# Making the rounding constant of the weights on ScalarE, loading tables and q/k weights first, in a new order

**Trace summary.** How to read it: one execution, slowest core, us unless ns; L and a number is a source line. 1 busy time by engine, 2 the same in 40 slices (tenths; PEclk the granted TensorE clock), 3 DMA queues, 4 the chain that set the end, 5 groups by cost and what they waited for, 6 DMA issues and landing times.

```text
span 142.4 us, 2260 instructions; the slowest of 8 cores (136.5 to 142.4 us)
## 1 busy us (share of the span) xinstructions
PE 103.3 (73%) x700; PEld 52.7 (37%) x704; DVE 117.6 (83%) x271; ACT 76.4 (54%) x148; POOL 80.5 (57%) x73
## 2 busy tenths in 40 slices
PE   0091721962899774998899999999899966647652
PEld 0180601831355221343544475543444442313330
DVE  5636997994387999999999999999969695999921
ACT  4005440453347765468777878896879835323130
POOL 7602179469973679276919868339168726246000
PEclk9999555598556999779999999999999999985555
DMA  5899944427543083330733120000000001010011
GB/s 90 200 296 239 357 188 62 78 37 150 119 134 96 2 163 70 100 115 6 157 76 102 39 86 0 0 6 5 3 0 2 5 0 37 0 37 0 2 37 37
DMA packets 12787, 11.15 MB, mean 78 GB/s; under 512 B 1371, under 2 KB 11099, under 8 KB 12775
## 3 DMA queue, kind: packets, MB, share of 16 engines
q1 hardware_dynamic: 11879, 10.62, 29.0%
q10 hardware_dynamic: 896, 0.39, 1.7%
HBM read 7.21 MB, written 2.88 MB: 71 GB/s over the span
## 4 chain that ended last, share of the span: by engine, by line
PE 33%; DVE 30%; ACT 9%; issue 9%; DMA 6%; POOL 5%; ACTq 4%; SPq 1%; POOLq 0%; DVEq 0%
DVE nm L854 11%; PE ps L560 6%; PE ps L546 6%; DMA tables_sb<-in_tables 6%; PE ps L572 5%; PE ps L588 5%; ACTq L433 3%; DVE w_raw L398 3%; ACT probs L718 2%; PE ps L648 2%; PE ps L631 2%; DVE hg L963 1%; POOL qk_rest L1178 1%; PE ps L666 1%; ACT tanh_sb L795 1%
## 5 line engine op out<-in xcount | busy, mean ns | idle before, releaser
L854 DVE TENSOR_REDUCE nm<-ps 128x2 f32<-128x512 f32 x64 | 41.4, 681 | 5.8 <-PE ps L546 5.5
L718 ACT ACTIVATE probs<-ps 128x512 f32<-128x512 f32 x64 | 35.7, 596 | 10.3 <-PE ps L560 9.5
L546 PE MATMUL ps<-k_stack,q_stack 96*128 96x256 bf16 x128 | 26.3, 300 | 10.6 <-DMA k_stack<-parts_sb 5.6
L560 PE MATMUL ps<-q_stack,k_stack 99*128 99x512 bf16 x64 | 23.3, 407 | 0.9 <-DMA q_stack<-nm_t 0.5
L546 PEld LDWEIGHTS ps<-k_stack,q_stack 96*128 96x128 bf16 x128 | 10.3, 104 | 26.5 <-DVE nm L854 10.8
L572 PE MATMUL ps<-probs,v_sb 128*32 128x256 f32 x256 | 19.2, 403 | 0.2 <-ACT o_sb L724 0.2
L1197 POOL TENSOR_TENSOR w_r<-w_raw,w_quanta 128x1024 bf16<-128x1024 f32 x6 | 12.8, 2128 | 5.7 <-DVE w_raw L398 5.7
L1202 POOL TENSOR_TENSOR w_q<-w_r,w_pow 128x1024 bf16<-128x1024 bf16 x6 | 12.2, 2037 | 4.0 <-DVE w_r L1060 4.0
L588 PE MATMUL ps<-xn,w_attn_sb 128*128 128x256 f32 x16 | 8.3, 622 | 6.5 <-POOL xn L1143 6.5
L404 POOL TENSOR_TENSOR y<-inter,inv 128x512 f32<-128x512 f32 x6 | 6.4, 1065 | 11.2 <-DVE inv L986 11.2
L1188 POOL TENSOR_TENSOR w_raw<-w_raw,w_inv 128x1024 f32<-128x1024 f32 x6 | 11.5, 1909 | 0.3 <-DVE w_inv L1044 0.3
(11 more groups left out here) (96 smaller groups left out, 204.2 us busy)
## 6 DMA issues: line engine op xcount, KB each, us to landing
parts_scratch<-parts_sb SPq DMA_DIRECT2D x12, 192.0 KB, 3.5
q_stack<-parts_scratch SPq DMA_DIRECT2D x12, 96.0 KB
k_stack<-parts_scratch SPq DMA_DIRECT2D x6, 192.0 KB
w_raw<-in_w_gate SPq DMA_DIRECT2D x2, 512.0 KB, 8.1
w_raw<-in_w_up SPq DMA_DIRECT2D x2, 512.0 KB, 10.6
w_raw<-in_w_down SPq DMA_DIRECT2D x2, 512.0 KB, 7.0
x_in<-in_x SPq DMA_DIRECT2D x4, 128.0 KB, 7.6
c_in<-in_ctx SPq DMA_DIRECT2D x4, 128.0 KB, 7.0
```

What stands on the lines that cost most here:

```text
L546: mm = nc.tensor.matmul(ps[:, S_BANK + hh, qt * T:(qt + 1) * T], q_stack[0:STACK_ROWS, slot, hh, tile, qt * P:(qt + 1) * P], k_stack[0:STA ...
L560: nc.tensor.matmul(ps[:, T_BANK + kt, :], k_stack[0:SHIFT_ROWS, slot, tile, kt * P:(kt + 1) * P], q_stack[0:SHIFT_ROWS, slot, :, tile, :], ...
L718: nc.scalar.activation(probs[:, (n // 4) % 2, (n // 2) % 2, n % 2, :], ps[:, T_BANK + n % 2, :], ACT.Exp, scale=HD ** -0.5).then_inc(s_exp, 1)
L854: nc.vector.tensor_reduce(nm[:, b, NM.index("maximum"), at:at + NQ], ps[:, S_BANK + n % 2, :].rearrange("p (q k) -> p q k", q=NQ), AX.X, A ...
```

**Starting point.**

| | before |
|---|---|
| time, median of 3 runs | 144.14 us |
| profiled execution: its own time | 144.3 us |
| profiled execution: span of the slowest core | 142.4 us |
| spans of the 8 cores | 136.5 to 142.4 us |
| busy PE / DVE / ACT / POOL | 103.3 / 117.6 / 76.4 / 80.5 us |
| chain that ended last, by engine | PE 33%, DVE 30%, ACT 9%, issue 9%, DMA 6%, POOL 5% |

**Reference program.**

```python
def _quantize_elem(x, ebits, mfrac, max_norm):
    ax = jnp.abs(x)
    priv = jnp.floor(jnp.log2(jnp.where(ax == 0, 1.0, ax)))
    min_exp = float(-2 ** (ebits - 1) + 2)
    priv = jnp.maximum(priv, min_exp)
    scale = jnp.exp2(priv - mfrac)
    q = jnp.round(x / scale) * scale
    return jnp.clip(q, -max_norm, max_norm)
...
def _q_act(x):  return _quantize_mx(x, 2, 3.0, 2.0, 7.5)     # per block of 32
def _q_w(w):    return _quantize_mx(w, 2, 1.0, 2.0, 6.0)
def _mx_linear(x, w):
    return jnp.einsum('bsh,oh->bso', _q_act(x), _q_w(w))
...
# x, ctx: (64, 64, 256) float32; 8 heads of 8 channels; w_gate, w_up (1024, 256); w_down (256, 1024)
x = x + xattn(layernorm(x), ctx)      # q, k, v = 1x1 projections + bias, rope on q and k, softmax(q k / sqrt(8)) v, projection
h = layernorm(x)
inter = silu(_mx_linear(h, w_gate)) * _mx_linear(h, w_up)
x = x + _mx_linear(inter, w_down)
```

**Modification.** ScalarE makes the absolute value of the scaled weights times 2^22 from the upper halves of their words (`weight_anchor`), and VectorE applies a floor to it in one pass; before, VectorE cut out the exponent bits in one pass and applied floor and factor in another. The q and k weights are loaded apart from the v and output weights, and the tables ahead of the first weight chunk. All steps of the order are new; the rows of `AT` below are those of the start and of the weights.

```diff
--- before.py
+++ after.py
@@ -54,7 +54,6 @@
 BLOCK = 32
 EPS = 1e-5
 EXPONENT = 0x7F800000
-EXPONENT_16 = 0x7F80
 ONE_OVER = float(254 << 23)
 ACT_ONE_OVER = float((254 - 4) << 23)
 
@@ -63,111 +62,112 @@
 ACT_UNIT = 16.0
 INTER_UNIT = ACT_UNIT ** 3 / 2.0
 
-W_STEP = 0.25
-W_ROUND = 1.5 * 2.0 ** 22
+W_ROUND = 2.0 ** 22
+W_FLOOR = 0.25 * 1.5 * W_ROUND
 W_CLIP = 1.5
 CHUNK = FF * T // P // 2
 CHUNKS = 6
 
 
 AT = {
-    "parts_out": (35, 72, 115),
+    "parts_out": (38, 63, 110),
-    "stacks": (21, 27, 50, 52, 90, 98, 132, 153),
+    "stacks": (18, 27, 52, 54, 80, 103, 130, 151),
-    "project_qk": (4, 5, 13, 15, 30, 34, 43, 57),
+    "project_qk": (3, 4, 13, 15, 31, 34, 53, 58),
-    "project_v": (3, 29, 122, 169),
+    "project_v": (18, 20, 127, 173),
-    "evacuate_qk": (5, 6, 16, 19, 33, 44, 51, 75),
+    "evacuate_qk": (4, 5, 17, 18, 34, 40, 58, 68),
-    "first_tiles": (21, 34),
+    "first_tiles": (20, 36),
-    "high": (14, 27, 57, 98),
+    "high": (13, 31, 51, 80),
-    "middle": (20, 32, 65, 107),
+    "middle": (15, 35, 59, 100),
-    "evacuate_v": (7, 43, 124, 171),
+    "evacuate_v": (19, 42, 131, 175),
-    "ln1_stats": (0, 7, 22, 23),
+    "ln1_stats": (0, 6, 20, 22),
-    "ln1_moments": (1, 8, 24, 25),
+    "ln1_moments": (1, 8, 23, 24),
-    "ln1_scales": (2, 10, 26, 34),
+    "ln1_scales": (2, 9, 27, 28),
-    "w_add": (32, 79, 109, 131, 171, 198),
+    "w_add": (40, 80, 121, 142, 171, 196),
-    "w_round": (27, 29, 52, 65, 66, 96, 97, 106, 127, 128, 130, 155, 156, 166, 191, 193, 195, 238),
+    "w_round": (34, 55, 78, 89, 118, 138, 139, 161, 162, 186, 187, 236),
+    "w_anchor": (32, 75, 88, 127, 153, 172),
-    "normalise_x": (3, 12, 28, 42),
+    "normalise_x": (3, 11, 30, 40),
-    "rest": (30, 61, 103),
+    "rest": (32, 53, 96),
-    "low": (33, 68, 113),
+    "low": (37, 60, 105),
-    "w_scaled": (21, 43, 72, 115, 142, 184),
+    "w_scaled": (31, 34, 63, 100, 112, 121),
-    "w_subtract": (37, 86, 120, 135, 174, 215),
+    "w_subtract": (48, 82, 130, 146, 177, 200),
-    "w_quant": (57, 98, 149, 156, 209, 246),
+    "w_quant": (56, 90, 154, 163, 211, 245),
-    "w_amax": (5, 13, 19, 20, 28, 58),
+    "w_amax": (5, 18, 19, 29, 58, 59),
-    "w_power": (9, 21, 36, 85, 86, 135),
+    "w_power": (7, 21, 26, 62, 94, 109),
-    "w_inverse": (12, 37, 41, 103, 107, 182),
+    "w_inverse": (12, 25, 53, 95, 111, 119),
-    "first_rotation": (6, 11, 14, 15, 16, 17, 18),
+    "first_rotation": (10, 11, 13, 14, 15, 16, 17),
-    "rope": (18, 20, 22, 49, 51, 52, 76, 79, 92),
+    "rope": (18, 19, 21, 38, 42, 46, 68, 71, 75),
-    "ln1_rstd": (2, 11, 27, 35),
+    "ln1_rstd": (2, 10, 29, 36),
...
 }
-STEPS = 315
+STEPS = 312
 VECTOR_INNER = (2 * PAIRS - 2, 2 * PAIRS - 1)
 POOL_ADDS = ()
 
@@ -209,7 +209,7 @@
         up_t = sb("up_t", [P, NH, FF], BF16)
         down_t = sb("down_t", [P, 8, T], BF16)
         w_raw = sb("w_raw", [P, 3, 2 * CHUNK])
-        w_quanta = sb("w_quanta", [P, 2, CHUNK], BF16)
+        w_anchor = sb("w_anchor", [P, 2, CHUNK], BF16)
         w_r = sb("w_r", [P, 2, CHUNK], BF16)
         w_q = sb("w_q", [P, 3, 2 * CHUNK], BF16)
         w_am = sb("w_am", [P, 3, 2 * CHUNK // BLOCK])
@@ -281,7 +281,8 @@
         s_one = sem("ones_tile_set")
         s_ones = sem("max_rows_ones_set")
         s_clear = sem("q_stacks_cleared")
-        s_wattn = sem("attention_weights_loaded")
+        s_wqk = sem("q_and_k_weights_loaded")
+        s_wvo = sem("v_and_output_weights_loaded")
         s_tables = sem("tables_loaded")
         s_ident = sem("ident_ready")
         s_wraw = [sem(f"w_raw_loaded{c}") for c in range(CHUNKS)]
@@ -289,7 +290,7 @@
         s_wpow = sem("w_power")
         s_winv = sem("w_inv_ready")
         s_wy = sem("w_scaled")
-        s_we = sem("w_exponent")
+        s_wa = sem("w_magnitude")
         s_wc = sem("w_round_const")
         s_wt = sem("w_rounded_up")
         s_wt_v = sem("w_rounded_up_by_vector")
@@ -395,7 +396,7 @@
 
             eng.wait_ge(s_wc, c + 1)
             y = chunk(w_raw, c)
-            ops.tensor_tensor(y, y, w_quanta[:, c % 2, :], ALU.add).then_inc(done, 1)
+            ops.tensor_tensor(y, y, w_anchor[:, c % 2, :], ALU.add).then_inc(done, 1)
 
 
         def inner_scale(eng, ops, done, p, n):
@@ -488,10 +489,11 @@
                 sp.dma_start(out_pairs[p], out_sb[:, p % 2, :]).then_inc(s_sto[p % 2], 16)
 
             load_x(0)
-            sp.dma_start(w_attn_sb[:, :, :], w_attn).then_inc(s_wattn, 16)
+            sp.dma_start(w_attn_sb[:, 0:4, :], w_attn[:, 0:4, :]).then_inc(s_wqk, 16)
             load_ctx(0)
+            sp.dma_start(tables_sb[:, :], tables).then_inc(s_tables, 16)
             load_weight_chunk(0)
-            sp.dma_start(tables_sb[:, :], tables).then_inc(s_tables, 16)
+            sp.dma_start(w_attn_sb[:, 4:6, :], w_attn[:, 4:6, :]).then_inc(s_wvo, 16)
             load_x(1)
             load_ctx(1)
             for c in range(1, 4):
@@ -579,7 +581,7 @@
             def project_qk(p, half):
 
                 if p == 0:
-                    pe.wait_ge(s_wattn, 16)
+                    pe.wait_ge(s_wqk, 16)
                 pe.wait_ge(s_xn, p + 1)
                 pe.wait_ge(s_cin[p], 16)
                 take(M0 + half, frees=(s_qke, 4 * p + 2 * half + 2))
@@ -590,7 +592,7 @@
 
             def project_v(p):
                 if p == 0:
-                    pe.wait_ge(s_wattn, 16)
+                    pe.wait_ge(s_wvo, 16)
                 pe.wait_ge(s_cin[p], 16)
                 take(M2, frees=(s_v, p + 1))
                 for kt in range(NQ):
@@ -795,6 +797,13 @@
                 nc.scalar.activation(tanh_sb[:, n, :], ps[:, M0, :], ACT.Tanh,
                                      scale=ACT_UNIT / 2.0).then_inc(s_tanh, 1)
 
+            def weight_anchor(c):
+
+                act.wait_ge(s_wy, c + 1)
+                wait(act, s_wr, c - 1)
+                nc.scalar.activation(w_anchor[:, c % 2, :], chunk(w_raw, c).bitcast(BF16)[:, 1::2], ACT.Abs,
+                                     scale=W_ROUND).then_inc(s_wa, 1)
+
             def evacuate_weights(k, h):
                 act.wait_ge(s_wtr, 2 * k + h + 1)
                 dst = (gate_t, up_t)[k][:, h, :] if k < 2 else down_t[:, :, h * P:(h + 1) * P]
@@ -829,6 +838,8 @@
                     gate(i // 2, i % 2)
                 for i in due(step, "evacuate_iq"):
                     evacuate_iq(i // 2, i % 2)
+                for c in due(step, "w_anchor"):
+                    weight_anchor(c)
                 for i in due(step, "evacuate_weights"):
                     evacuate_weights(i // 2, i % 2)
 
@@ -1046,15 +1057,10 @@
 
             def weight_round(c, stage):
 
-                y, quanta, r = chunk(w_raw, c), w_quanta[:, c % 2, :], w_r[:, c % 2, :]
+                anchor, r = w_anchor[:, c % 2, :], w_r[:, c % 2, :]
                 if stage == 0:
-                    dve.wait_ge(s_wy, c + 1)
-                    wait(dve, s_wr, c - 1)
-                    nc.vector.tensor_scalar(quanta.bitcast(I16), y.bitcast(I16)[:, 1::2], EXPONENT_16, None,
-                                            ALU.bitwise_and).then_inc(s_we, 1)
-                elif stage == 1:
-                    dve.wait_ge(s_we, c + 1)
-                    nc.vector.tensor_scalar(quanta, quanta, W_STEP, W_ROUND, ALU.max, ALU.mult).then_inc(s_wc, 1)
+                    dve.wait_ge(s_wa, c + 1)
+                    nc.vector.tensor_scalar(anchor, anchor, W_FLOOR, None, ALU.max).then_inc(s_wc, 1)
                 else:
                     dve.wait_ge(s_wr, c + 1)
                     nc.vector.tensor_scalar(r, r, W_CLIP, -W_CLIP, ALU.min, ALU.max).then_inc(s_wclip, 1)
@@ -1128,7 +1134,7 @@
                     if c not in POOL_ADDS:
                         weight_add(dve, nc.vector, s_wt_v, c)
                 for i in due(step, "w_round"):
-                    weight_round(i // 3, i % 3)
+                    weight_round(i // 2, i % 2)
 
 
         @block.gpsimd
@@ -1194,7 +1200,7 @@
                 else:
                     pool.wait_ge(s_wt_v, c + 1)
                 wait(pool, s_wq, c - 1)
-                nc.gpsimd.tensor_tensor(w_r[:, c % 2, :], chunk(w_raw, c), w_quanta[:, c % 2, :], ALU.subtract
+                nc.gpsimd.tensor_tensor(w_r[:, c % 2, :], chunk(w_raw, c), w_anchor[:, c % 2, :], ALU.subtract
                                         ).then_inc(s_wr, 1)
 
             def weight_quantised(c):
```

More of the change, by code:

```diff
@@ L73 @@
 AT = {
-    "parts_out": (35, 72, 115),
-    "stacks": (21, 27, 50, 52, 90, 98, 132, 153),
-    "load_max": (48, 71, 99, 124, 147, 168, 198, 226),
-    "store": (270, 289, 312, 314),
+    "parts_out": (38, 63, 110),
+    "stacks": (18, 27, 52, 54, 80, 103, 130, 151),
+    "load_max": (51, 75, 88, 122, 142, 165, 199, 222),
+    "store": (267, 288, 309, 311),
     "scores_t": (
[3 rows of a table removed]
[3 rows of a table added]
     ),
     "scores": (
[3 rows of a table removed]
[3 rows of a table added]
     ),
     "pv": (
```

(93 more changed lines are left out.)

**Effect.** The kernel now needs 3.0% less time.

The kernel after takes 139.94 us (median of 4 runs, 138.84 to 140.34) against 144.22 us before (4 runs): a ratio of 0.970, 95% interval 0.965 to 0.975. The profiled execution took 140.0 us, with a span of 137.3 us on its slowest core. The eight cores lie between 135.9 and 137.3 us; before they lay between 136.5 and 142.4 us. The middle of the eight went from 139.6 to 136.55 us, so in these two executions 3.05 us of the 5.1 us between the slowest cores are common to the cores, and the rest is that none of them lags any more. Times are medians of all executions, but the ratios leave out those in which a die ran slower at a lower granted clock, so a ratio need not be the exact quotient of two times.

The account below looks back on a forecast made before the run. Bounds: a chain of single steps to 24.4 us, VectorE from 50 to 65, VectorE and TensorE to 110, then dependencies. Sum: 144.1 - 2.5 (start) - 2 (VectorE) + 0.5 (ScalarE) - 1 (order) = 139.1 us, range 135.8 to 143.0.

Parts of the forecast that it names:

- The parts of the first pair complete at 17 us: Start: with earlier tables and an uninterrupted first rotation, the first pair's parts complete at 17 us instead of 20.35, 3.3 us earlier.
- 2.5 us of that reach the scores: Start: of the 3.3 us gained on the first pair's parts, 2.5 us should survive to the first scores.
- 5.2 us off VectorE, worth 2 us: Weight chunks: VectorE loses six 861 ns passes, 5.2 us; counted as 2 us because TensorE allows little beyond 65 us.
- 1.1 us for each of ScalarE's passes, charged 0.5 us: Weight chunks: ScalarE gains six passes of 1,024 elements, estimated at 1.1 us each; 0.5 us charged to the total.
- The new order, 1 us: Order of steps: 1 us in favour, since the fourth pair's normalisation now precedes the first chunk's subtraction.
- The way to end slower: ScalarE's 1.1 us passes delay exponentials, TensorE pauses and stays longer at the 0.68 clock: 146.5 us; chance of slower 0.08.

**Why the prediction was right, and where it was not.**

The kernel was predicted at 139.1 us and took 139.94 us, 4.3 us less than before. The sum came within 0.9 us by luck in part: 2.5 us of it came from a start that gained nothing, and the two other gains did not hold as separate terms.

- **Main cause.** The gain comes from two parts together: the first pass over the raw weights leaves VectorE for ScalarE, and the new order gives that hand-over room. Putting VectorE's two passes back in the new order takes 147.15 us, 7.2 us more than the kernel after. Moving the pass in the old order, at the steps where VectorE's pass had stood, takes 148.12 us, and 142.77 us when the two engines have room, only 1 us less than before. The new order alone takes 147.44 us. What the passes do is shown in the traces: they stand in front of row maxima, and TensorE waits for those. With VectorE's two passes back in the new order, one directly behind the other, one such wait was 2.33 us long. It made its stretch 3.0 us longer than in the kernel after on two cores whose clock stayed at 1.00, and 5.0 us longer on the slowest core, where the clock then was 0.50 for 6 us. So the lower clock adds to the cost on most cores and is not the whole of it. From the first row maxima to the end, the kernel after takes 100.6 to 101.1 us on every core; before took 103.1 to 103.5 us on the three cores whose clock held from 52 to 110 us, and 104.9 to 105.6 us on the other five.
- **The parts of the first pair complete at 17 us.** Right: 16.59 us.
- **2.5 us of that reach the scores.** This step failed. The first scores start at 24.30 us, 24.38 before. The tiles' transfers, issued from 16.69 us on, stood behind 1 MB of weights; with those issued later the scores start at about 20 us. Even then nothing is gained at the end (139.66 us): TensorE next waits for the third pair's normalisation, and on three cores, up to 34.00 us on the slowest, for a later tile, whose transfer was issued behind the moved weights. With the old loads put back the kernel takes 139.63 us: the new loads are worth nothing here.
- **5.2 us off VectorE, worth 2 us.** The direction was right. The net saving was 3.2 us of busy time, partly because the clip went from 417 to 617 ns and the floor pass from 408 to 510 ns. Its value was no fixed number: 1 us in the old order with room, 4 us lost without it, 7.2 us in the new order. Reading it off VectorE's and TensorE's busy shares (the 2 us) missed two things: one of these passes can take 2 us instead of 0.4 to 0.7 us beside a GpSimd instruction, and the wait behind it can cost clock.
- **1.1 us for each of ScalarE's passes, charged 0.5 us.** The duration was right, 1.06 us. The charge was the wrong kind: the pass costs little when VectorE comes to its result later, and 7.7 us of waiting when it does not.
- **The new order, 1 us.** Mis-sized, and not a term of its own. With VectorE's passes it costs 3.4 us (147.44 against 144.06); with ScalarE's pass it is what separates 142.77 from 139.63 us. With ScalarE's pass it gains up to the last row maxima and gives back about 1.4 us behind them: from there to the end a core needs 42.7 us or more, before 41.1 to 41.3. The reason given, that the fourth pair's normalisation now precedes the first chunk's subtraction, was not tried.
- **The way to end slower.** It was to be exponentials delayed by ScalarE's passes, then pauses of TensorE and a lower clock, 146.5 us. The second half of it is what every slower variant shows, at 147.1 to 148.1 us: pauses of TensorE, and a clock below 1.00 somewhere from 52 to 110 us on six to eight cores. But it began on VectorE, with its own long passes or with its wait for ScalarE's, and the change avoids it: the kernel after has no core below 1.00 there.

The Trainium skill describes in "TensorE: Matmul & The Clock Gate", Part 1: The HAM clock gate, a clock of 1.2 GHz for an idle and 2.4 GHz for a busy TensorE; with the two passes back side by side the trace of the slowest core agrees, 1.00 before the pause and 0.50 after it, while on two other cores the clock stayed at 1.00 after the same wait.

What stays open: what within the new order matters, and whether another order with VectorE's two passes would do better than 147.1 us; the order of before does, with 144.1. Both places tried for the pass were in an order made for ScalarE's. Why the cores of the kernel after lie closer together was not tried, but its trace says where: the first row maxima are in place between 35.3 and 36.7 us, before between 33.0 and 37.3, and from 52 to 110 us no core loses clock, where five did.

**What to carry to other kernels.**

When work moves to another engine, move its consumer too: leave room between the two in-order streams, or the engine that was relieved waits for the one that helps. The same move was worth +4 and -1 us with nothing but six steps changed. Look at what stands in front of the instructions that feed TensorE: one wait of 2.33 us there made its stretch 3 us longer, and 5 us where the clock fell as well. A trace of one core can't tell these apart; compare the cores that kept their clock with those that did not. And a faster start is worth only what the next queue lets through; see where its transfer lands before counting it, and what moves behind a transfer that you put later.

**What the hardware showed.**

- A VectorE pass of bf16 that takes 0.43 us for the other five chunks took 2.02 us beside a GpSimd instruction begun 0.56 us earlier, and ended 0.3 us after it; in the kernel after it began 0.16 us ahead of that GpSimd instruction and took 0.42 us. The int16 pass took between 0.68 and 2.13 us. In the profile this is busy time, not waiting. The Trainium skill says in "SBUF — State Buffer", Who interferes with whom, that VectorE in its two-port modes, which such `tensor_scalar` passes can enter, and GpSimd share a pair of ports, and that whoever issues first holds it for the whole instruction; the trace agrees, by the ends of the two instructions at 82.05 and 81.76 us.
- On one core TensorE's clock was 1.00 up to a pause of 2.33 us (busy 0.37 us from 80 to 82 us), and was 0.50 from 82 to 88 us though TensorE was busy again from 82.7 us on. On another core of the same execution a pause of 2.33 us (busy 0.45 us from 80 to 82 us) left it at 1.00.
- A transfer of 48 KB, issued at 18.21 us, 5 us after 1 MB of weights, let its scores start 6.1 us later; with that megabyte issued later the scores started 2.3 us after the issue (17.91 and 20.18 us).
